# The rounding of the rotation angles moved from VectorE to ScalarE in a state-space loop

**Profile.** The page is one execution under the profiler, slowest core; times in us unless marked ns, Lnnn a source line. Parts: engine busy times, 40 slices in busy tenths (PEclk is TensorE's granted clock), DMA queues, the critical chain, the costliest instruction groups (busy, mean ns, idle before and its releaser), DMA issues. The chain is left out here.

```text
span 6188.0 us, 142529 instructions
## 1 busy us (share of the span) xinstructions
PE 5016.3 (81%) x47932; PEld 3233.3 (52%) x47932; DVE 4339.3 (70%) x8754; ACT 2756.6 (45%) x4162; POOL 1190.8 (19%) x2987
## 2 busy tenths in 40 slices
PE   4887788788878869948996997899799486686799
PEld 2555555555555545534664665566466344454455
DVE  3888788688878845548767876877877366566455
ACT  2554455345445522114663664465366353453321
POOL 2111000111111010022430441243044121222100
PEclk8888788888888879979997998999899698898999
DMA  2443344344334420020102112010110111112300
GB/s 77 95 99 82 100 100 96 91 94 97 87 100 99 95 81 7 14 72 16 29 22 57 28 26 61 17 29 21 50 30 24 54 50 63 46 45 68 98 14 14
DMA packets 220581, 363.32 MB, mean 59 GB/s; under 512 B 59556, under 2 KB 133300, under 8 KB 218820
## 3 DMA queue, kind: packets, MB, share of 16 engines
q1 hardware_dynamic: 220100, 356.78, 21.9%
HBM read 136.03 MB, written 66.65 MB: 33 GB/s over the span
## 5 line engine op out<-in xcount | busy, mean ns | idle before, releaser
L966 ACT ACTIVATE n_PT<-n_PS 128x1024 f32<-128x1024 f32 (+1 forms) x768 | 778.1, 1017 | 317.6 <-PE n_PS L865 147.2
L728 POOL TENSOR_SCALAR_AFFINE_SELECT n_PT<-n_PT 128x256 f32<-128x256 f32 (+2 forms) x2048 | 653.1, 346 | 850.8 <-ACT n_PT L966 805.4
L1026 DVE TENSOR_REDUCE n_mp<-n_PS 128x1 f32<-128x512 f32 (+3 forms) x1536 | 738.3, 550 | 111.3 <-PE n_PS L817 75.6
L1529 PE MATMUL s_PS<-s_RX,s_RB 64*128 64x192 f32 x4096 | 552.6, 425 | 136.2 <-DVE s_E L1923 74.6
L1529 PEld LDWEIGHTS s_PS<-s_RX,s_RB 64*128 64x128 f32 x4096 | 454.6, 248 | 262.0 <-issue 156.3
L1026 DVE TENSOR_REDUCE a_mp<-a_PS 128x1 f32<-128x512 f32 (+3 forms) x768 | 381.2, 552 | 188.2 <-PE a_PS L817 168.1
L1767 ACT ACTIVATE s_E<-s_PS 128x512 f32<-128x512 f32 x512 | 278.4, 596 | 464.5 <-PE s_PS L1518 463.9
L252 PE MATMUL m_ps<-m_xT,m_W 128*128 128x512 f32 x1024 | 464.5, 596 | 2.5 <-DVE m_Wd L431 2.5
L817 PE MATMUL n_PS<-n_KT,n_QT 112*128 112x512 bf16 (+3 forms) x1536 | 425.3, 340 | 46.0 <-DMA n_QT<-n_mst 16.8
L1923 DVE TENSOR_TENSOR s_E<-s_E,s_PS 128x512 f32<-128x512 f32 x512 | 332.9, 681 | 171.1 <-ACT s_Btok L1778 170.3
L883 PE MATMUL n_PS<-n_PT,n_Vst 128*9 128x128 f32 x12288 | 411.6, 274 | 34.3 <-POOL n_PT L728 25.5
(11 more groups left out here) (483 smaller groups left out, 10264.1 us busy)
## 6 DMA issues: line engine op xcount, KB each, us to landing
s_CS<-s_AK SPq DMA_DIRECT2D x1024, 128.0 KB, 2.4
s_tauB<-s_tau_rows SPq DMA_DIRECT2D x272, 128.0 KB, 2.5
n_QT<-n_mst SPq DMA_DIRECT2D x128, 128.0 KB
n_q_parts<-n_Qp SPq DMA_DIRECT2D x48, 256.0 KB
n_QT<-n_q_parts SPq DMA_DIRECT2D x128, 96.0 KB
s_DR<-s_decays SPq DMA_DIRECT2D x512, 3.0 KB
s_DW<-s_decays SPq DMA_DIRECT2D x512, 3.0 KB
s_xs_rows<-s_Y SPq DMA_DIRECT2D x4, 2048.0 KB, 7.8
```

The costliest lines, as they stand in the source:

```text
L728: return self.pool.affine_select(out=x, in_=x, compare_op=ALU.is_ge, fill=0.0, base=base, pattern=[[0, n] for n in shape[:-1]] + [[sign, s ...
L966: act.activation(self.PT[g % 2][:, u, 0:n], self.ubuf(at)[:, 0:n], ACT.Exp).then_inc(self.s["P_taken"], 1)
L1026: ins = dve.tensor_reduce(self.mp[:, k0 // 4, 0, i:i + 1], bank[:, col:col + kn * P], AX, ALU.max)
L1529: mm = pe.matmul(GB[1 - k % 2][:, hh, c, :], RB[q][r, t:t + P], RX[q][r, 2 * k + c, :], start=True, stop=True)
```

**Old kernel.**

| | before |
|---|---|
| median of 3 runs (lowest to highest) | 6190.37 us (6181.09 to 6199.17) |
| profiled execution, own time | 6189.88 us |
| its span | 6188.0 us |
| busy in the span: TensorE, VectorE, ScalarE, GpSimd | 5016.3, 4339.3, 2756.6, 1190.8 us |
| busy in a stretch of 372 us of the loop (678 to 1050): TensorE, VectorE, ScalarE, GpSimd | 310.95, 326.10, 189.07, 33.59 us |
| mean granted TensorE clock in that stretch | 0.79 of full |

**Reference program.**

```python
dt = jax.nn.softplus(dt_raw + dt_bias)
a = jnp.exp(-jnp.exp(A_log) * dt)
phi = jnp.cumsum(dt, axis=1)[..., None] * rope_freqs
Bh = _rope(Bh, phi)     # v1*cos(phi) - v2*sin(phi), v1*sin(phi) + v2*cos(phi)
Ch = _rope(Ch, phi)
...
h = a_t[..., None, None] * h + u_t[..., None] * b_t[:, :, None, :]
y = jnp.einsum('bhpn,bhn->bhp', h, c_t)
```

**Patch.** The two rounding operations go from VectorE to ScalarE, as one `Identity` activation with scale and bias and one `Copy` with a bias, placed after the fourth `Btok` copy of the group's second pair and ahead of that pair's `decays`. The wait for `rep1` goes with them. VectorE keeps the subtraction (`rests`) and waits for the new semaphore `kk_ready`. The angles of the first two groups of a batch are made by `angles` as before.

```diff
+        rounding = sb("rounding", [P, 1])
...
+                pool.memset(rounding[:, :], ROUND)
...
-                def pairs(first, last):
+                def turns_whole(m):
+
+                    act.wait_ge(s["rep1"], rep.next(128))
+                    act.wait_ge(s["tau_loaded"], phi.next(64))
+                    act.activation(kk[:, :], tauB[:, :], ACT.Identity, bias=rounding[:, 0:1], scale=freq[:, bass.ds(m, 1)])\
+                       .then_inc(s["own_act"], 1)
+                    act.wait_ge(s["own_act"], own.next())
+                    act.activation(kk[:, :], kk[:, :], ACT.Copy, bias=-ROUND).then_inc(s["kk_ready"], 1)
+
+                def pairs(m, first, last):
                     for q in range(2):
                         for k in range(4):
                             act.wait_ge(s["G_ready"], Gr.next())
...
                                stage()
+                        if q and not last:
+                            turns_whole(m + 2)
                         if q == 0 and not last:
                             trig()
                         if not (last and q):
...
+                def rests(m):
+                    dve.wait_ge(s["kk_ready"], kkr.next())
+                    phi.n += 64
+                    dve.scalar_tensor_tensor(out=ang[:, :], in0=tauB[:, :], scalar=freq[:, bass.ds(m, 1)], in1=kk[:, :],
                                              op0=ALU.mult, op1=ALU.subtract).then_inc(s["angle_ready"], 1)
...
                         if q and not last:
-                            dve.wait_ge(s["rep1"], rep[1].base + rep[1].n + 8 * 16)
-                            angles(m + 2)
+                            rests(m + 2)
```

More of the change, by code:

```diff
@@ L1216, in ssd_stage @@
                  "dt_raw log_ready LT_ready L_split L_stored XS_stored XS_loaded tok_ready Ltok_ready Dm_ready Lend_ready Dc_ready we_arg we_ready "
-                 "bc_sum bc_root bc_normed staged vT_ready vT_copied U_done U_staged tau_ready tau_stored tau_loaded angle_ready trig_ready rep0 rep1 "
+                 "bc_sum bc_root bc_normed staged vT_ready vT_copied U_done U_staged tau_ready tau_stored tau_loaded angle_ready trig_ready kk_ready rep0 rep1 "
                  "D_loaded0 D_loaded1 RB_ready RX_ready L_ready E_ready G_ready W_ready Btok_ready U_ready S_ready "
@@ L1742, in _ @@
                     "angle_ready", "G_ready", "L_ready", "Y_ready", "g_ready", "gT_ready", "var")
-                own = Cursor(act, s["own_act"])
+                own, phi, rep = Cursor(act, s["own_act"]), Cursor(act, s["tau_loaded"]), Cursor(act, s["rep1"])
                 act.wait_ge(s["const"], 1)
@@ L1852, in body @@
                 def body(b, more):
[L1853 to L1856, removed]
+                    pairs(0, True, False)
+                    with loop(act, GROUPS - 2, (anr, 1), (Gr, 8), (Lr, 8), (Yr, 2), (own, 2), (phi, 64), (rep, 128)) as m:
+                        pairs(m + 1, False, False)
+                    pairs(GROUPS - 1, False, True)
                     anr.n += 1
                     between(True, more)
+                    phi.n += 128
+                    rep.n += 128
                 between(False, True)
+                phi.n += 128
+                rep.n += 128
                 batches(act, body, (tr, 4), (zr, 8), (absr, 1), (ltk, 1), (Dcr, 1), (wea, 1), (bcs, 1), (vt, 8),
                         (anr, GROUPS + 1), (Gr, 4 * PAIRS), (Lr, 4 * PAIRS), (Yr, PAIRS), (gr, 1), (gTr, 8),
-                        (var, 1), (own, GROUPS + 3))
+                        (var, 1), (own, 2 * GROUPS + 2), (phi, 64 * (GROUPS + 1)), (rep, 128 * GROUPS))
             @block.vector
@@ L1872, in _ @@
                 rep = cur(dve, "rep0", "rep1")
+                kkr = Cursor(dve, s["kk_ready"])
                 dve.wait_ge(s["const"], 1)
@@ L1896, in angles @@
                     dve.scalar_tensor_tensor(out=ang[:, :], in0=tauB[:, :], scalar=f, in1=kk[:, :],
+                                             op0=ALU.mult, op1=ALU.subtract).then_inc(s["angle_ready"], 1)
+                def rests(m):
+                    dve.wait_ge(s["kk_ready"], kkr.next())
+                    phi.n += 64
+                    dve.scalar_tensor_tensor(out=ang[:, :], in0=tauB[:, :], scalar=freq[:, bass.ds(m, 1)], in1=kk[:, :],
                                              op0=ALU.mult, op1=ALU.subtract).then_inc(s["angle_ready"], 1)
@@ L2123, in body @@
                     with loop(dve, GROUPS - 2, (phi, 64), (Ur, 2), (Er, 8), (Btr, 8), (Tr, 2), (rep[0], 128), (rep[1], 128),
-                              (own, 8)) as m:
+                              (own, 6), (kkr, 1)) as m:
                         pairs(m + 1, False, False)
@@ L2134, in _ @@
                         (rep[0], 128 * GROUPS), (rep[1], 128 * GROUPS), (groot, 1), (gTr, 8), (outr, 4), (std, 1),
-                        (own, 3 * PAIRS + 2 * (GROUPS + 1) + OWN))
+                        (own, 3 * PAIRS + 4 + OWN), (kkr, GROUPS - 1))
 def nsa_stage(nc, x_in, x_out, scratch, w):
```

**Forecast.** The prediction took the 27.3 us state-space loop, with the rounding inside a loop through the DMA queue, as the bound. It added 3.4 us for each of 60 groups, 204 us, giving 6394 us, between 6325 and 6455.

**After the run.** Run time went up by 3.1%.

| | before | after |
|---|---|---|
| median of 4 runs (lowest to highest) | 6185.73 us (6177.1 to 6199.17) | 6378.42 us (6371.96 to 6382.4) |
| ratio to before, 95% interval | | 1.0311 (1.0292 to 1.0329) |
| span of the profiled execution | 6188.0 us | 6368.4 us |

The kernel is 192.7 us slower. In the profiled executions all of the difference lies in the state-space layer. Its last ScalarE operation, the root of the last normalization, started at 2252.5 us before and starts at 2435.1 us now, 182.6 us later; the spans differ by 180.4 us.

The account below looks back on a forecast made before the run.

Parts of the forecast that it names:

- ScalarE only looks free: Before the second pair's Exp, ScalarE had waited 6.47 us, but `turns_whole` must first wait for `rep1`, landing near 819.74.
- The exponentials 4.3 us late: Second pair's Exp, at 817.68 before: rounding, two operations priced 1.09 us each, ends near 822.0, so it starts 4.3 us late.
- Weights 3.2 us late: VectorE's weights for the next pair, at 823.52 before, start 3.2 us later, behind late scores and the `Btok` copy.
- Nothing gives it back, since the rounding lies in a loop through the queue: Between groups: next Sin, the replications behind it and next `rep1` shift along, so the delay is not recovered.
- 3.4 us for each of 60 groups, 204 us: State-space loop: loss taken per group, 15 groups in each of 4 batches, 204 us in all.
- The strongest way to the other side, 6099 us: If replication lands while ScalarE waits anyway, Exp stays and VectorE's 1.52 us are won 60 times; faster by over 0.3%: 0.06.

**Why the prediction was right on the cause, and where a term was off.**

The main cause: the two rounding operations overwrite a tile that the DMA queue is still copying out, so the wait for those copies moved with them from VectorE to ScalarE, ahead of the exponentials. ScalarE takes its instructions in order: with nothing moved but a wait for these copies set ahead of its exponentials, they started 2.04 us late. With the rounding in a tile of its own and the wait left on VectorE, the kernel took 6091.6 us; with that one wait put on ScalarE again, 6378.0 us, as slow as the changed kernel with 6378.4 us.

Point by point:

- **ScalarE only looks free.** The forecast was that the 6.47 us in which ScalarE had waited cannot be used, since the copies out of the angles' tile land only after that wait has ended. So it was: the rounding waits 7.15 us, until 2.12 us after the last issue of the second replication; the forecast took 1.98 us from the first replication.
- **The exponentials 4.3 us late.** Measured 4.43 us against the issue of the second replication. Two Exp over half the columns were the price of one rounding operation, 1.09 us; the first took 1.24 us, the second 1.06 us. The Trainium skill, "ScalarE: Activation LUTs", section "What ACT_TABLE_LOAD costs", gives an activation with immediate scale and bias 186 ns + 0.833 ns for each element of a row, and about 93 ns more for each per-partition operand: by estimate 1.04 us for the second and 1.22 us for the first, which has two such operands. The trace agrees, with 1.06 and 1.24 us.
- **Weights 3.2 us late.** Measured 3.31 us, again from the issue of the second replication. About 1 us of the delay was absorbed as forecast, since VectorE's own angle operations had held the weights before. With the wait alone and no rounding on ScalarE, the Exp came 2.04 us late and the kernel lost 57.6 us, 0.96 us for each of 60 groups: again about 1 us less than the delay.
- **Nothing gives it back, since the rounding lies in a loop through the queue.** The next cosines and sines, the replications behind them and the next wait shifted along. In one group of the changed kernel the queue issued the second replication at 833.94 us, the rounding came at 841.02, the Exp at 843.25, the last Sin ended at 855.63, the queue issued the next first replication from 855.88 and the next second one from 864.64: once around is 30.70 us, the time of a group. From one cosine activation to the next, 13 groups of the second batch took 400.24 us where they had taken 355.16 us, 30.8 us a group for 27.3.
- **3.4 us for each of 60 groups, 204 us.** This term was mis-sized by a little: 192.7 us, 3.2 us a group. The group that was read, 27.3 us, was one of the shorter ones. Another batch had taken 362.15 us for its 13 groups before, 27.9 us each, and took 399.95 us after, 30.8 us each, so it lost 2.9 us a group.
- **The strongest way to the other side, 6099 us.** Its condition, that the copies land while ScalarE waits anyway, did not hold. Its price came close: where ScalarE did the rounding with no wait in front of it, the kernel took 6091.6 us. But that was partly luck. The price was 1.52 us won in each of 60 groups, and the trace shows groups that won nothing and groups that won 2 us (last section). Putting the wait into ScalarE's queue cost about 286 us on top.

How the delay spread is in the queues. TensorE could not refill the decay banks before the exponentials had emptied them, and stood 458.2 us there in place of 153.5; the copies of keys come behind in ScalarE's program, so VectorE stood 364.1 us before the weights in place of 171.1. The Trainium skill, "TensorE: Matmul & The Clock Gate", section "Architectural detail: the array is 16× 32×32, not 1× 128×128", calls ScalarE's queue a strict FIFO. The trace agrees: with the rounding and its wait behind the exponentials, the Exp was released by TensorE again, and the kernel took 6217.5 us.

TensorE's clock is not the cause. Here are 13 groups of the second batch and 13 of the third, before and then after. The view is busy time by stretch: bounds, length, busy time and instructions of TensorE, its weight loads, VectorE, ScalarE and GpSimd, mean granted clock, DMA share, GB/s.

```profile
719.58:1074.74 355.16, 300.36 (x2868) 205.16 (x2864) 315.53 (x404) 183.64 (x299) 26.81 (x52) 0.81 0.42 98
1256.84:1618.99 362.15, 296.41 (x2860) 209.96 (x2861) 314.94 (x405) 183.75 (x299) 40.96 (x52) 0.84 0.41 96
```

```profile
760.47:1160.71 400.24, 290.97 (x2860) 206.59 (x2852) 300.73 (x377) 211.90 (x325) 43.08 (x52) 0.83 0.38 87
1351.25:1751.20 399.95, 292.75 (x2860) 206.31 (x2852) 300.95 (x377) 211.89 (x325) 44.29 (x52) 0.82 0.38 87
```

The granted clock rose a little in the one batch (0.81 to 0.83) and fell a little in the other (0.84 to 0.82), and TensorE's busy time fell in both, while both lost 2.9 to 3.5 us a group. Within the changed kernel the clock did not move the time of a group either: two groups of the third batch took 30.6 us each at a granted clock of 0.72 (from 1382.89 to 1444.09 us), and those behind them 30.7 us at 0.83.

**What to carry to other kernels.**

When work moves to an engine that looks idle, the waits of its operands move with it: find when the buffer that it writes comes free, and what stands behind it in that engine's program. Here the same work in a buffer of its own, with no wait ahead of it, made the kernel 1.5% faster, and in the old buffer 3.1% slower. Where no buffer can be spared, put the waiting work behind what others need (3.1% became 0.6%), or wait only for the copies out of the half that is overwritten (0.7%).

**What was not expected of the hardware.**

With the rounding in a tile of its own and no wait ahead of it, the kernel gained 1.49 us a group, where the trace of the kernel before let 0.4 us be expected. There TensorE's product across the chunks ended at 824.24 us, just ahead of the scores that the earlier weights would have released:

```profile
823.18 1.06 PE L1558 MATMUL s_PS<-s_RX,s_S 128*16 128x128 f32 x16
824.25 2.05 PE L1529 MATMUL s_PS<-s_RX,s_RB 64*128 64x192 f32 x16
```

That took TensorE's times as fixed. In the kernel with the tile of its own, two neighbouring groups took 26.0 and 25.3 us at mean granted clocks of 0.74 and 0.93. The same view of these two groups:

```profile
821.80:847.80 26.00, 23.31 (x218) 15.40 (x217) 22.67 (x30) 15.81 (x26) 3.26 (x4) 0.74 0.44 101
847.80:873.10 25.30, 20.45 (x223) 14.63 (x222) 22.94 (x30) 16.33 (x26) 3.48 (x5) 0.93 0.43 99
```

In that kernel's timeline of TensorE, the 16 score products at the end of one group took 2.93 us at a granted clock of 0.50, which is 1.2 GHz, and those at the end of the next took 1.57 us at 1.00, which is 2.4 GHz:

```profile
842.32 2.93 PE L1532 MATMUL s_PS<-s_RX,s_RB 64*128 64x192 f32 x16 [0.27 <-DVE s_RX L1939]
...
868.30 1.57 PE L1532 MATMUL s_PS<-s_RX,s_RB 64*128 64x192 f32 x16 [1.13 <-DVE s_RX L1939]
```

The 1.49 us are therefore a mean of unlike groups. Taken from one cosine activation to the next, eleven groups of this kernel ran at a granted clock of 0.81, and nine of these took 27.2 to 27.3 us, the time that groups at 0.81 had taken in the kernel before: the one from 743.28 to 770.60 us took 27.32 us with VectorE busy for 22.91, and one of the kernel before, from 829.00 to 856.32 us, took 27.32 us with VectorE busy for 24.31. In those nine nothing of the relief came through. The gain lies in the other groups, most of them at 0.87 or 0.93, which took 25.1 to 26.7 us. The clock alone does not give it either, since in the kernel before groups at 0.87 took 27.2 us. Whether the earlier weights raised the clock was not tested by a run.
